# Splitting the z products and the channel averages into four column groups of TensorE

**Profile.** The page is one execution under the profiler, slowest core; times in us unless marked ns, Lnnn a source line. Parts: engine busy times, 40 slices in busy tenths (PEclk is TensorE's granted clock), DMA queues, the critical chain, the costliest instruction groups (busy, mean ns, idle before and its releaser), DMA issues.

```text
span 114.8 us, 2145 instructions; the slowest of 8 cores (113.1 to 114.8 us)
## 1 busy us (share of the span) xinstructions
PE 102.4 (89%) x582; PEld 61.1 (53%) x582; DVE 100.1 (87%) x247; ACT 74.4 (65%) x195; POOL 67.6 (59%) x144
## 2 busy tenths in 40 slices
PE   4974899999899999999999999999999999988800
PEld 3744485653555556455546753853754555744400
DVE  6051894996999999999999999999999999999991
ACT  4024449999899889798799897576298666430000
POOL 5005104805949999279196699597929859199000
PEclk9999999999999999999999999999999999999975
DMA  2989999999999499653059969596965065978794
GB/s 58 256 246 296 319 300 335 361 326 325 353 301 274 102 207 378 140 124 161 0 111 198 273 252 205 212 289 116 285 132 204 2 128 117 364 149 273 305 358 164
DMA packets 6555, 25.83 MB, mean 225 GB/s; under 512 B 784, under 2 KB 784, under 8 KB 6544
## 3 DMA queue, kind: packets, MB, share of 16 engines
q1 hardware_dynamic: 5040, 19.79, 49.1%
q0 software_dynamic: 1504, 5.91, 26.9%
HBM read 10.36 MB, written 9.44 MB: 172 GB/s over the span
## 4 chain that ended last, share of the span: by engine, by line
DVE 27%; issue 19%; POOL 18%; PE 15%; DMA 12%; ACT 4%; SPq 2%; POOLq 0%; DVEq 0%
POOL s_wide L384 16%; DVE z_ps L579 15%; DMA x_sb<-x 12%; PE z_ps L458 10%; DVE x_sb L587 5%; PE rows_ps L442 4%; DVE y_sb L579 4%; POOL x_sb L390 2%; ACT act_junk L334 2%; SPq L296 1%; ACT s_rows L354 1%; DVE beta L560 1%; SPq L298 1%; DVE var L529 1%; DVE stat_ps L552 0%
## 5 line engine op out<-in xcount | busy, mean ns | idle before, releaser
L384 POOL PARTITION_BROADCAST s_wide<-s_rows x128 | 59.4, 586 | 29.3 <-ACT s_rows L354 26.2
L458 PE MATMUL z_ps<-x_sb,wt 128*128 128x288 f32 x256 | 74.4, 425 | 2.5 <-DVE x_sb L587 1.7
L458 PEld LDWEIGHTS z_ps<-x_sb,wt 128*128 128x128 f32 x256 | 44.9, 190 | 29.3 <-DVE x_sb L587 11.9
L579 DVE SCALAR_TENSOR_TENSOR z_ps<-z_ps,beta,s_wide 128x576 f32<-128x576 f32 x44 | 36.0, 819 | 0.6
L334 ACT ACTIVATE act_junk<-x_sb 128x1152 bf16<-128x1152 f32 x30 | 34.6, 1154 | 2.1 <-DMA x_sb<-x 1.3
L587 DVE TENSOR_TENSOR x_sb<-z_ps,x_sb 128x576 f32<-128x576 f32 x44 | 33.3, 756 | 0.6
L442 PE MATMUL rows_ps<-x_sb,summing 128*32 128x288 f32 x256 | 22.2, 418 | 1.9 <-DMA x_sb<-x 1.8
L326 ACT ACTIVATE s_rows<-rows_ps 128x288 f32<-128x288 f32 x32 | 12.9, 402 | 12.0 <-PE rows_ps L442 11.3
L354 ACT ACTIVATE s_rows<-s_rows,s_bias,inv_var 128x288 f32<-128x288 f32 x32 | 18.3, 618 | 2.9 <-DVE s_bias L535 2.7
L579 DVE SCALAR_TENSOR_TENSOR y_sb<-z_ps,beta,s_wide 128x576 f32<-128x576 f32 x20 | 16.1, 814 | 1.0 <-DVE beta L560 0.7
L390 POOL DMA_DIRECT2D x_sb<-y_sb x10 | 8.9, 891 | 8.1 <-DVE y_sb L579 8.1
(11 more groups left out here) (37 smaller groups left out, 34.3 us busy)
## 6 DMA issues: line engine op xcount, KB each, us to landing
x_sb<-x SPq DMA_DIRECT2D x16, 576.0 KB, 17.7
out<-x_sb SPq DMA_DIRECT2D x15, 576.0 KB, 3.3
x_sb<-y_sb POOLq DMA_DIRECT2D x10, 576.0 KB, 5.2
w_in<-w SPq DMA_DIRECT2D x2, 448.0 KB, 9.5
out<-x_sb SPq DMA_DIRECT2D x2, 288.0 KB, 2.2
b_in<-b POOLq DMA_DIRECT2D x2, 3.5 KB, 8.4
```

Source lines behind the costliest of these rows:

```text
L384: nc.gpsimd.partition_broadcast(s_wide[:, p % S_RING, ROW * j:ROW * (j + 1)], s_rows[row, p % ROW_RING], channels=C).then_inc(s_spread, 1)
L458: mm = nc.tensor.matmul(z_of(p, a)[:, k], wt[:, layer], unit_of(x_sb[:, g], a)[:, k], start=True, stop=True)
L579: nc.vector.scalar_tensor_tensor(out=to, in0=z, scalar=beta[:, column:column + 1], in1=unit_of(s_wide[:, p % S_RING], a), op0=ALU.add, op1 ...
```

**Timings so far.**

| what | value |
|---|---|
| time, median of 3 runs | 118.04 us (117.54 to 118.58) |
| the profiled execution: span of its slowest core | 114.8 us (cores 113.1 to 114.8 us) |
| granted TensorE clock, mean of the slowest core | 0.982 |
| PE busy | 102.4 us (89%), 582 matmul passes |
| PEld busy | 61.1 us (53%), 582 weight loads |
| DVE busy | 100.1 us (87%) |
| ACT busy | 74.4 us (65%) |
| POOL busy | 67.6 us (59%) |
| chain of waits, by engine | DVE 27%, issue 19%, POOL 18%, PE 15%, DMA 12%, ACT 4% |

**Reference program.**

```
def _L0_conv_ref(x, offsets, tumor_center, kernel_w, kernel_b):     # L1 the same
    ...                                                             # the grid is not used
    kern = jnp.einsum('bchw,fc->bfhw', x, kernel_w) + kernel_b[None, :, None, None]
    kern = kern.reshape(B, O, K, H, W)
    out = jnp.einsum('bchw,bokhw->bohw', x, kern)
    return out

def _gn(v, G=32, eps=1e-5):
    B_, H_, W_, C_ = v.shape
    g = v.reshape(B_, H_, W_, G, C_ // G)
    m = jnp.mean(g, axis=(1, 2, 4), keepdims=True)
    s = jnp.var(g, axis=(1, 2, 4), keepdims=True)
    return ((g - m) / jnp.sqrt(s + eps)).reshape(v.shape)

x = x + _L0_conv_ref(_gn(x), ...)      # x: (4, 128, 192, 192) float32
x = x + _L1_conv_ref(_gn(x), ...)
```

**Change tried.** Each matmul of z, and each matmul of the averages over channels, becomes four, with 32 columns of the weights each, into 32 partitions of the output each. The moving data of the four are the same. Nothing else differs.

```diff
@@ add_channels
-                nc.tensor.matmul(stat_ps[:, 0:2 * at.stop].rearrange("p (j g) -> p j g", j=2), averaging[:],
-                                 x_sums[:, :, of], start=True, stop=True).then_inc(stat_ready, 1)
+                for j in range(ROWS):
+                    part = slice(QUADRANT * j, QUADRANT * (j + 1))
+                    mm = nc.tensor.matmul(stat_ps[part, 0:2 * at.stop].rearrange("p (j g) -> p j g", j=2),
+                                          averaging[:, part], x_sums[:, :, of], start=True, stop=True)
+                mm.then_inc(stat_ready, 1)
@@ products
                 for k in range(Z_BANKS):
-                    mm = nc.tensor.matmul(z_of(p, a)[:, k], wt[:, layer], unit_of(x_sb[:, g], a)[:, k], start=True,
-                                          stop=True)
+                    for j in range(ROWS):
+                        part = slice(QUADRANT * j, QUADRANT * (j + 1))
+                        mm = nc.tensor.matmul(z_of(p, a)[part, k], wt[:, layer, part], unit_of(x_sb[:, g], a)[:, k],
+                                              start=True, stop=True)
                 mm.then_inc(prod_ready, 1)
```

**Outcome.** Run time went down by 0.54%.

| | time, median of 20 runs | range |
|---|---|---|
| before | 118.19 us | 117.54 to 118.83 |
| with the change | 117.55 us | 116.87 to 118.47 |

The ratio is 0.9946, with a 95% interval of 0.9920 to 0.9972: 0.5% faster, about 0.64 us.

What follows compares the result with a forecast made beforehand. The prediction took TensorE and VectorE both to be near their limit, with VectorE hiding most of TensorE's gain late in the kernel. Sum: 118.0 - 1.1 = 116.9 us, 8 in 10 between 115.2 and 118.8 us.

Steps and rivals of the forecast that it cites:

- The four passes run side by side: z products in four column groups: four passes side by side, four more about 0.24 us later, as read from the channel sums.
- The other outcome it named: Passes of two z banks don't overlap: 5 us more of PE, some 3 us showing, 121 us; slower by over 1%: 0.16.
- A z unit 0.1 us shorter, 6 us of TensorE time: z on TensorE: 0.24 us a step, about 1.0 to 1.1 us a unit, 0.1 us less, times 64 units.
- such a saving: Changes between z and channel sums on TensorE may also need less drain; no size given.
- Little of this on the path: Late in the kernel VectorE has 0.14 us idle in 15, so a faster TensorE gives nothing there.
- 1.1 us back from VectorE's idle time between 15 and 30 us: VectorE idles 2.45 us there while TensorE is full; about 1.1 us returns, part of the rest being input not there yet.

**Why the forecast had the right direction and the wrong size.**

**The main cause.** The change spares TensorE some 11 us of work (an estimate, below) and makes the kernel hardly faster, because VectorE's work sets the pace through most of it. With both kernels at full clock, VectorE's multiplications, from the 5th to the 64th, took 87.63 us before and 87.17 us after. When VectorE's additions were cut to half of their columns in both, splitting z alone was worth 3.7 us (112.83 to 109.15 us); with the additions whole it was worth 0.19% (116.60 against 116.80 us, interval from 0.4% faster to no difference). The gain was hidden behind VectorE, not missing.

**The four passes run side by side: right.** The forecast read this from the channel sums, eight passes of 418 ns that were over in 0.69 us. Sixteen passes of z now take 1.15 us at full clock where four took 1.24 us. The other outcome it named, a bank costing 0.62 us and a unit 1.24 us, did not occur.

**A z unit 0.1 us shorter, 6 us of TensorE time: the size was luck, the reason wrong.** The forecast took the four passes of a unit as 0.27 to 0.28 us apart and expected 0.24 us a step from the split. But with additions halved, so that TensorE was not held back, each z unit behind the first in a row cost 0.97 us, four steps of 0.24 us, unsplit and split alike (five units: 5.05 and 4.85 us). The saving comes at the switches between z and the 32-column channel sums: 0.20 us for a row of units between two sums, however long, and 0.14 us for the sums (0.62 to 0.48 us). The forecast named such a saving and gave it no number. An estimate from the unheld places of these traces: 20 rows of units between two sums at 0.20 us and 17 beside an average at 0.08 to 0.17 us make some 6 us, the figure forecast for z. The 31 sums make 4 us more, and the split averages 1 us. With z alone split, the averages stand as 128 columns between 32-column work and take some of it back, which leaves about 7 us.

In the kernel before the first weight load of the sums comes 0.39 us after the last load of z, put down to issue; when z has 32 columns too, the sums start 0.97 us after z instead of 1.17. The Trainium skill (TensorEngine Tiling (Array Packing), Key Properties) says that a change of the array's tiling mode drains TensorE, while different tiles load and multiply in parallel. The traces agree. It also fits that two groups of 64, which still differ from the sums' 32, left the sums at 0.62 us and the time no better (ratio 1.0036, 1.0007 to 1.0065).

**Little of this on the path, since VectorE is busy 14.86 of 15 us late in the kernel: right.** This was the reading that mattered most. With the change at full clock VectorE is busy for 14.79 us of the same stretch.

**1.1 us back from VectorE's idle time between 15 and 30 us: this is the step that failed.** VectorE was idle for 2.45 us there while TensorE was busy for 14.51 us, and the forecast took that as VectorE waiting for TensorE. It was not. In this stretch VectorE's waits before the change were 1.2 us for ScalarE's square of the root, and 0.7 us ahead of the first multiplication of a batch, which started 1.11 us after GpSimd began to spread sums for it; with the change at full clock they were 1.1 and 0.7 us, again 1.11 us after GpSimd's start, and VectorE was busy for 12.32 us instead of 12.55. VectorE's waits from 15 to 30 us (us in all, times, longest), before:

```profile
DVE stat_ps L548 <- ACT squared_root L347: 1.2, 1, 1.2
DVE y_sb L579 <- DVE beta L560: 0.7, 1, 0.7
```

With the change at full clock:

```profile
DVE stat_ps L553 <- ACT squared_root L347: 1.1, 1, 1.1
DVE y_sb L584 <- DVE beta L565: 0.7, 1, 0.7
DVE z_ps L584 <- PE z_ps L463: 0.3, 1, 0.3
```

The only wait for TensorE among them is one of 0.3 us with the change, early in the stretch. What came back was about 0.45 us in all, and behind this stretch: a few delays of up to 0.22 us between an addition and the next multiplication, where z came late. The measured 0.64 us (0.5%) is about half of the 1.1 us that was forecast, and in later runs on two chips the change gave 0.24% (from 0.5% faster to no difference) and 0.42% (0.1% to 0.8%). The measured time of 117.55 us did lie in the range of 115.2 to 118.8 us, which is wide enough to hold the unchanged kernel too.

**The clock: not foreseen, and open in part.** In the runs that gave 0.5%, the cores' mean granted clock was 0.84 to 0.99 with the change, and lay mostly below 0.95; in the later runs compared, on three chips, the change or z alone ran at 0.97 to 0.99. At the lowered clock of 0.81 a split z unit takes 1.19 us, where an unsplit one took 1.16 us at full clock, so there the clock takes back what the change gives: from the 5th to the 64th multiplication a core at 0.81 took 88.88 us, 1.7 us more than at full clock. That the kernel before was slowed in its runs as well is likely: its 118.19 us answer to spans of 116.4 us, 1.6 us above its profile. But no clock was recorded in those runs, so it is argued and not shown. The split may have a part in the lowered clock: a core below 0.975 came in 7 of the 28 later runs compared that have z in four groups, and in none of the 54 of the kernel before. What set it as low as 0.84 is open, and so is any part that the clock had in 0.5% against 0.2 to 0.4%.

**What to carry to other kernels.**

An engine that is busy in a stretch in which another is idle need not be what the other waits for: look up in the waits and the timeline who ends each gap before counting it as a gain. To see what a saving hangs on, compare one unit with several in a row: here it came once for each row, at the switch, and not for each pass. To see what a faster engine is worth, lighten the one that hides it in both versions; the difference that appears is what a later change of that engine can collect. Before subtracting two profiles, see whether each one's span agrees with the times it is to explain.

**What the runs showed of the hardware.**

Mixing matmuls of 128 and of 32 output columns costs time at each change. With 32 columns in both, at the same clock, the 288-column sums went from 0.62 to 0.48 us, a single unit of 576 columns between two of them from 1.17 to 0.97 us, and five such units in a row from 5.05 to 4.85 us. Within a row, four groups of 32 cost what one matmul of 128 costs: 0.97 us a unit. The busy time hardly tells: PE's busy time for z fell only from 73.0 to 70.3 us between the two kernels with halved additions, since passes overlap and each is recorded as longer (422 and 407 ns) than the time from it to the next.

The granted clock of TensorE took a value of 0.81 of 2.4 GHz, between its two levels, for tens of microseconds of dense matmuls, on all eight cores in the first profile of the change, and with the same kernel not once in the profiles on two chips later. With z alone split two of eight cores had it, for some 10 us. It came to pairs of cores and not to a whole die at once. From 30 to 45 us core 0, which had 1.00 like core 1, and core 2, which had 0.81 like core 3, of the same die:

```profile
30.00:45.00 15.00, 13.73 (x236) 6.44 (x228) 14.40 (x36) 13.23 (x38) 13.00 (x28) 1.00 0.91 260
30.00:45.00 15.00, 15.00 (x223) 7.35 (x216) 14.37 (x36) 13.60 (x35) 12.72 (x27) 0.81 0.90 261
```

Core 1, one of those with the least of it:

```profile
45.00:60.00 15.00, 13.50 (x220) 6.05 (x220) 14.67 (x39) 12.97 (x38) 9.14 (x19) 1.00 0.53 120
60.00:75.00 15.00, 14.41 (x219) 7.13 (x212) 14.60 (x34) 12.16 (x29) 13.01 (x29) 0.89 0.84 242
75.00:90.00 15.00, 14.97 (x221) 7.14 (x216) 14.34 (x35) 9.91 (x28) 10.83 (x25) 0.81 0.59 153
```

For 220 and 221 passes PE was busy 13.50 us of 15 at full clock and 14.97 us at 0.81. The Trainium skill (TensorE: Matmul & The Clock Gate, Part 1) describes a peak-current limiter that takes a whole die to 13/16 of the clock under dense matmuls on several of its cores. The value of 13/16 agrees with the 0.81 here. That it takes the whole die doesn't: cores 0 and 1 kept 1.00 while cores 2 and 3 had 0.81. Nor does it fit the two chips whose profiles of the same kernel on all eight cores stayed at 0.98 to 0.99.
